# A mixture-of-experts router with its bias in PSUM and the eight-largest instruction in place of arithmetic on masks

## What was changed

- Bias: the PSUM bank of the second convolution has four slots for every row tile instead of three. ScalarE writes the bias into the fourth (`bias_set`) once the bank is free, TensorE waits for that ahead of the second convolution, and VectorE's one sum over four slots replaces sum and addition.
- Choice: seven `max` instructions (one for each tile of rows: the eight largest of ten, in order), then seven `max_index` instructions (the positions of these eight) replace both calls of `choose` and the step between them. One comparison makes both one-hot rows from the positions.
- Counts: `low_weights(0, 3, False)`, one product of three matmuls, moves from ahead of the counts to behind them. Six products (18 matmuls) stand between the second convolution and the counts where there were seven (21).
- Starts: the running sum is made with a leading zero, so `bst` is a view of it; the subtraction goes, and a memset is added ahead of the wait for the second convolution.
- Slots: `placed` and `slot` are made in two steps, for the first choice and for the second, and each increments `slot_done`. POOL waits for 1 ahead of the scatters 0 to 6 and for 2 ahead of 7 to 13, so a wait now stands in front of each scatter.

```diff
+        by_tap = ps[4][:, 2 * (KRC + 1) * E:(NT + 2) * (KRC + 1) * E].rearrange("p (i k e) -> p i k e", k=KRC + 1, e=E)
@@ POOL
-            pool.wait_ge(S("slot_done"), 1)
             for n in range(TOP * NT):
+                pool.wait_ge(S("slot_done"), n // NT + 1)
                 pool.indirect_dma_start(xs_dram, ...)
@@ TensorE
             pe.wait_ge(S("gelu_done"), 4)
+            pe.wait_ge(S("bias_set"), 1)
             for i in range(NT + 2):
-                a = i * KRC * E + 2 * E
-                taps = ps[4][:, a:a + 2 * KRC * E].rearrange("p (t x) -> p t x", x=2 * E)[:, :, 0:E]
+                a = (i * (KRC + 1) + KRC - 1) * E
+                taps = ps[4][:, a:a + KRC * KRC * E].rearrange("p (t x) -> p t x", x=KRC * E)[:, :, 0:E]
...
             low_weights(0, 0, False)
-            low_weights(0, 3, False)
...
             ins.then_inc(S("count_mm"), 1)
+            low_weights(0, 3, False)
             with_high(1, 1)
@@ ScalarE
+            act.wait_ge(S("h2_done"), len(LN_GROUPS))
+            A(by_tap[:, :, KRC, :], rows_s[:, R_RC2:R_RC2 + 1, 0:E].broadcast_to([P, NT, E]), ACT.Copy).then_inc(S("bias_set"), 1)
             high_part(0)
@@ VectorE
-            link(V.tensor_reduce(L[:], by_tap, AX.X, ALU.add))
-            link(V.tensor_tensor(L[:], L[:],
-                                 rows_s[:, R_RC2:R_RC2 + 1, 0:E].broadcast_to([P, NT, E]), ALU.add))
-            choose(0, L[:])
-            link(V.scalar_tensor_tensor(L2[:], pick[:, 0], NEG, L[:], ALU.mult, ALU.add))
-            choose(1, L2[:])
+            link(V.tensor_reduce(L[:], by_tap.rearrange("p i k e -> p i e k"), AX.X, ALU.add))
+            for i in range(NT):
+                ins = V.max(top8[:, i, :], L[:, i, :])
+            link(ins)
+            for i in range(NT):
+                ins = V.max_index(top8_e[:, i, :], top8[:, i, :], L[:, i, :])
+            link(ins)
+            numbers = iota[:, IOTA_B:IOTA_B + E].rearrange("p (k i e) -> p k i e", k=1, i=1).broadcast_to([P, TOP, NT, E])
+            chosen = top8_e[:, :, 0:TOP].rearrange("p i (k e) -> p k i e", e=1).broadcast_to([P, TOP, NT, E])
+            link(V.tensor_tensor(pick[:], numbers, chosen, ALU.is_equal))
             V.tensor_tensor(both[:, 0:NT, :], pick[:, 0], pick[:, 1], ALU.add).then_inc(S("both_done"), 1)
-            V.tensor_tensor(dm[:], best[:, 1, :], best[:, 0, :], ALU.subtract).then_inc(S("dm_done"), 1)
+            V.tensor_tensor(dm[:], top8[:, :, 1], top8[:, :, 0], ALU.subtract).then_inc(S("dm_done"), 1)
...
-            link(V.tensor_reduce(nblk[:], over[:], AX.X, ALU.add))
-            link(V.tensor_tensor_scan(bend[:], nblk[:], zero_s[:, 0:E], 0.0, ALU.add, ALU.add))
-            link(V.tensor_tensor(bst[:], bend[:], nblk[:], ALU.subtract))
+            link(V.tensor_reduce(nblk[:, 1:E + 1], over[:], AX.X, ALU.add))
+            link(V.tensor_tensor_scan(bends[:], nblk[:], zero_s[:, 0:E + 1], 0.0, ALU.add, ALU.add))
...
-            link(V.tensor_tensor(placed[:].rearrange("p k i e -> p k (i e)"), pick[:].rearrange("p k i e -> p k (i e)"),
-                                 place[:].rearrange("p (o i) e -> p o (i e)", o=1).broadcast_to([P, TOP, NT * E]), ALU.mult))
-            with nc.allow_low_precision(reason="whole numbers"):
-                V.tensor_reduce(slot[:], placed[:].rearrange("p k i e -> p (k i) e"), AX.X, ALU.add).then_inc(S("slot_done"), 1)
+            for k in range(TOP):
+                link(V.tensor_tensor(placed[:, k], pick[:, k], place[:], ALU.mult))
+                with nc.allow_low_precision(reason="whole numbers"):
+                    V.tensor_reduce(slot[:, k * NT:(k + 1) * NT], placed[:, k], AX.X, ALU.add).then_inc(S("slot_done"), 1)
```

More of the change, by code:

```diff
@@ L17 @@
 I32 = mybir.dt.int32
+U32 = mybir.dt.uint32
 ALU = mybir.AluOpType
@@ L227, in build @@
         L = sb("L", [P, NT, E])
-        L2 = sb("L2", [P, NT, E])
-        cand = sb("cand", [P, NT, E])
+        top8 = sb("top8", [P, NT, 8])
+        top8_e = sb("top8_e", [P, NT, 8], U32)
         pick = sb("pick", [P, TOP, NT, E])
         both = sb("both", [P, NT + 1, E], BF16)
-        best = sb("best", [P, TOP, NT])
-        first = sb("first", [P, TOP, NT])
         over = sb("over", [P, E, NT])
-        nblk = sb("nblk", [P, E])
-        bst = sb("bst", [P, E])
-        bend = sb("bend", [P, E])
+        nblk = sb("nblk", [P, E + 1])
+        bends = sb("bends", [P, E + 1])
+        bst, bend = bends[:, 0:E], bends[:, 1:E + 1]
         place = sb("place", [P, NT, E])
@@ L1305, in over_e @@
                 return ap.rearrange("p (i o) -> p i o", o=1).broadcast_to([P, NT, E])
[L1307 to L1314, removed]
-            dve.wait_ge(S("L_mm"), 1)
-            by_tap = ps[4][:, 2 * KRC * E:(NT + 2) * KRC * E].rearrange("p (i k e) -> p i e k", k=KRC, e=E)
-            link(V.tensor_reduce(L[:], by_tap, AX.X, ALU.add))
-            link(V.tensor_tensor(L[:], L[:],
-                                 rows_s[:, R_RC2:R_RC2 + 1, 0:E].broadcast_to([P, NT, E]), ALU.add))
-            choose(0, L[:])
-            link(V.scalar_tensor_tensor(L2[:], pick[:, 0], NEG, L[:], ALU.mult, ALU.add))
-            choose(1, L2[:])
+            link(V.memset(nblk[:, 0:1], 0.0))
+            dve.wait_ge(S("L_mm"), 1)
+            link(V.tensor_reduce(L[:], by_tap.rearrange("p i k e -> p i e k"), AX.X, ALU.add))
[8 more added lines that the diff above has]
+            link(V.tensor_tensor(pick[:], numbers, chosen, ALU.is_equal))
             V.tensor_tensor(both[:, 0:NT, :], pick[:, 0], pick[:, 1], ALU.add).then_inc(S("both_done"), 1)
-            V.tensor_tensor(dm[:], best[:, 1, :], best[:, 0, :], ALU.subtract).then_inc(S("dm_done"), 1)
+            V.tensor_tensor(dm[:], top8[:, :, 1], top8[:, :, 0], ALU.subtract).then_inc(S("dm_done"), 1)
             dve.wait_ge(S("count_mm"), 1)
@@ L1331, in _ @@
                                  iota[:, IOTA_P:IOTA_P + NT].rearrange("p (o k) -> p o k", o=1).broadcast_to([P, E, NT]), ALU.is_gt))
-            link(V.tensor_reduce(nblk[:], over[:], AX.X, ALU.add))
-            link(V.tensor_tensor_scan(bend[:], nblk[:], zero_s[:, 0:E], 0.0, ALU.add, ALU.add))
-            link(V.tensor_tensor(bst[:], bend[:], nblk[:], ALU.subtract))
-            link(V.scalar_tensor_tensor(place[:], bst[:].rearrange("p (o e) -> p o e", o=1).broadcast_to([P, NT, E]), float(P),
+            link(V.tensor_reduce(nblk[:, 1:E + 1], over[:], AX.X, ALU.add))
+            link(V.tensor_tensor_scan(bends[:], nblk[:], zero_s[:, 0:E + 1], 0.0, ALU.add, ALU.add))
+            link(V.scalar_tensor_tensor(place[:], bst.rearrange("p (o e) -> p o e", o=1).broadcast_to([P, NT, E]), float(P),
                                         counts[:, 0:NT, :], ALU.mult, ALU.add))
-            link(V.tensor_tensor(placed[:].rearrange("p k i e -> p k (i e)"), pick[:].rearrange("p k i e -> p k (i e)"),
-                                 place[:].rearrange("p (o i) e -> p o (i e)", o=1).broadcast_to([P, TOP, NT * E]), ALU.mult))
-            with nc.allow_low_precision(reason="whole numbers"):
-                V.tensor_reduce(slot[:], placed[:].rearrange("p k i e -> p (k i) e"), AX.X, ALU.add).then_inc(S("slot_done"), 1)
+            for k in range(TOP):
+                link(V.tensor_tensor(placed[:, k], pick[:, k], place[:], ALU.mult))
+                with nc.allow_low_precision(reason="whole numbers"):
+                    V.tensor_reduce(slot[:, k * NT:(k + 1) * NT], placed[:, k], AX.X, ALU.add).then_inc(S("slot_done"), 1)
             low_part(2)
@@ L1343, in _ @@
             V.tensor_tensor(wu12_l[:, 1], wu12[:, 1], wu_h[:, 2], ALU.subtract).then_inc(S("wu2_l"), 1)
-            link(V.tensor_tensor(past[:], bend[0:1].rearrange("p (o e) -> p o e", o=1).broadcast_to([1, NB, E]),
+            link(V.tensor_tensor(past[:], bend[0:1, :].rearrange("p (o e) -> p o e", o=1).broadcast_to([1, NB, E]),
                                  iota[0:1, IOTA_B:IOTA_B + NB].rearrange("p (j o) -> p j o", o=1).broadcast_to([1, NB, E]), ALU.is_le))
```

## What the kernel has to compute

```python
rc = conv1d_same(xt, rc_w1, rc_b1)            # 128 -> 128 channels, 3 taps
rc = jax.nn.gelu(rc, approximate=False)
rc = conv1d_same(rc, rc_w2, rc_b2)            # 128 -> 10 channels, 3 taps, with a bias
logits = jnp.transpose(rc, (0, 2, 1)).reshape(-1, E)      # (896, 10)
vals, idx = jax.lax.top_k(logits, K)          # K = 2
gv = jax.nn.softmax(vals, axis=-1)
gates = jnp.zeros((N, E), x.dtype).at[jnp.arange(N)[:, None], idx].set(gv)
h = jnp.einsum('nd,edh->enh', x2, e_w1) + e_b1[:, None, :]
h = jax.nn.elu(h)
eo = jnp.einsum('enh,ehd->end', h, e_w2) + e_b2[:, None, :]
y = jnp.einsum('end,ne->nd', eo, gates).reshape(B, T, d)
sh = conv1d_same(xt, sh_w1, sh_b1)            # the shared expert: 128 -> 512, 9 taps
sh = jax.nn.silu(sh)
sh = conv1d_same(sh, sh_w2, sh_b2)            # 512 -> 128
z = residual + y + sh                          # then a layer norm
```

## The kernel as it stood

| | |
|---|---|
| median of three runs | 160.81 us (160.63 to 161.34) |
| the profiled execution's own time | 160.29 us |
| its span, first to last instruction | 158.5 us |
| PE / PEld / DVE / ACT / POOL busy | 94% / 85% / 81% / 48% / 56% |
| mean granted TensorE clock | 0.993 |
| chain that ended last | PE 63%, POOL 13%, DVE 9%, DMA 7%, issue 4% |

### Profiler output for the unedited kernel

How to read it: one execution, slowest core, us unless ns; L and a number is a source line. 1 busy time by engine, 2 the same in 40 slices (tenths; PEclk the granted TensorE clock), 3 DMA queues, 4 the chain that set the end, 5 groups by cost and what they waited for, 6 DMA issues and landing times.

```text
span 158.5 us, 3075 instructions
## 1 busy us (share of the span) xinstructions
PE 148.8 (94%) x1015; PEld 134.2 (85%) x1015; DVE 128.5 (81%) x342; ACT 76.0 (48%) x200; POOL 88.0 (56%) x79
## 2 busy tenths in 40 slices
PE   7999879999998999999999999999999999999960
PEld 2799669999977638889999988999999999989730
DVE  0069999999998999879977766999999999892592
ACT  2324964220037778951044325777777777730030
POOL 3173899999999982003777711155544555551050
PEclk9999999999999999999999999999999999999997
DMA  5999999975960000000397129999899894001603
GB/s 165 282 418 397 280 214 278 210 72 99 188 110 4 0 0 4 0 0 0 76 346 271 63 69 285 385 408 378 293 328 299 277 345 163 33 33 32 221 0 116
DMA packets 19553, 28.30 MB, mean 179 GB/s; under 512 B 4838, under 2 KB 14193, under 8 KB 19538
## 3 DMA queue, kind: packets, MB, share of 16 engines
q1 hardware_dynamic: 16918, 21.42, 42.8%
q0 software_dynamic: 1696, 5.52, 14.5%
q10 hardware_dynamic: 924, 1.17, 2.6%
HBM read 19.67 MB, written 5.28 MB: 157 GB/s over the span
## 4 chain that ended last, share of the span: by engine, by line
PE 63%; POOL 13%; DVE 9%; DMA 7%; issue 4%; ACT 1%; SPq 0%; DVEq 0%; POOLq 0%
PE psum L623 14%; PE psum L740 13%; PE psum L752 13%; POOL xs_rows L495 8%; PE psum L531 4%; POOL prod L345 4%; PE psum L520 3%; PE psum L712 3%; DMA wring<-ys_rows 2%; DMA ys_rows<-yb,xid 2%; PE psum L554 2%; PE psum L727 2%; DVE stats L1147 2%; DVE raw L1285 1%; DMA xs_rows<-xT_s,slot 1%
## 5 line engine op out<-in xcount | busy, mean ns | idle before, releaser
L505 POOL DMA_INDIRECT ys_rows<-yb,xid x22 | 21.7, 986 | 25.5 <-ACT yb L1105 25.5
L1095 ACT ACTIVATE wu<-psum,wring 128x128 f32<-128x128 f32 x92 | 26.1, 369 | 11.4 <-PE psum L740 11.3
L1408 DVE SCALAR_TENSOR_TENSOR tb<-psum,wring,wu 128x128 f32<-128x128 f32 x92 | 25.9, 344 | 0.8
L752 PE MATMUL psum<-wring,tb 128*128 128x128 f32 x184 | 24.6, 277 | 0.0
L740 PE MATMUL psum<-xTb,wring 128*128 128x128 f32 x184 | 24.3, 275 | 0.0
L495 POOL DMA_INDIRECT xs_rows<-xT_s,slot x14 | 14.0, 998 | 17.2 <-DVE slot L1340 13.2
L740 PEld LDWEIGHTS psum<-xTb,wring 128*128 128x128 f32 x184 | 22.3, 192 | 0.5 <-issue 0.5
L752 PEld LDWEIGHTS psum<-wring,tb 128*128 128x128 f32 x184 | 22.4, 192 | 0.3
L623 PE MATMUL psum<-prod,ident_s 128*128 128x196 f32 (+1 forms) x120 | 21.6, 341 | 1.1 <-POOL prod L345 1.1
L623 PEld LDWEIGHTS psum<-prod,ident_s 128*128 128x128 f32 x120 | 21.1, 190 | 1.2 <-issue 1.2
L357 POOL TENSOR_TENSOR prod<-es,vt 128x3136 f32<-128x3136 f32 x3 | 19.4, 6461 | 0.2 <-ACT es L975 0.2
(11 more groups left out here) (182 smaller groups left out, 277.5 us busy)
## 6 DMA issues: line engine op xcount, KB each, us to landing
wring<-wexp SPq DMA_DIRECT2D x23, 514.0 KB, 5.1
wu<-raw POOLq DMA_DIRECT2D x2, 1536.0 KB, 11.7
raw<-wsh SPq DMA_DIRECT2D x2, 768.0 KB, 9.5
xs_rows<-zero_s SPq DMA_DIRECT2D x1, 1472.0 KB, 15.7
ys_rows<-zero_s SPq DMA_DIRECT2D x1, 896.0 KB, 17.4
xT_s<-xT SPq DMA_DIRECT2D x2, 384.0 KB, 5.6
wu<-wsh SPq DMA_DIRECT2D x1, 768.0 KB, 7.8
xb<-xs_rows SPq DMA_DIRECT2D x1, 585.0 KB, 6.6
```

What stands on the lines that cost most here:

```text
L505: pool.indirect_dma_start(ys_dram, bass.IndirectOffsetOnAxis(ap=xid[:, j:j + 1], axis=0), yb[:, j % NY, :], None)\
L752: ins = mm(ps[Y_BANK][:, 0:D], tb[:, j % NTT, c, :], wring[:, j % NR, W2 + c * P:W2 + (c + 1) * P], start=(c == 0), stop=(c == HC - 1))
L1095: ins = A(eb[:, j % NEB, c, :], ps[U_BANKS[j % NU]][:, c * P:(c + 1) * P], ACT.Exp, bias=wring[:, j % NR, B1 + c:B1 + c + 1])
L1408: ins = V.scalar_tensor_tensor(tb[:, j % NTT, c, :], ps[U_BANKS[j % NU]][:, c * P:(c + 1) * P], wring[:, j % NR, B1 + c:B1 + c + 1], eb[:, ...
```

## On the chip

Faster: a run takes 0.57% less time than it did.

The changed kernel takes 160.46 us (median of 20 runs, 159.37 to 162.63), the kernel before in the same comparison 161.34 us (20 runs): ratio 0.9943, 95% interval [0.9921, 0.9965], or 0.92 us with an interval of 0.56 to 1.27. (Executions over 1.5% above the fastest of their kernel, a slower state, are left out of the ratios, though not of the medians.) Two later comparisons of the same two kernels gave 0.9971 [0.9931, 1.0012] and 0.9932 [0.9908, 0.9956]. Weighted by the squares of their intervals the three make 0.9942, give or take 0.0015: 0.93 us, give or take 0.24. The forecast had the sign, the place and 0.4 us of it.

A forecast was written before the change was run, and what follows sets the result against it. The scatter path bounds the kernel, TensorE 0.2 us behind; only TensorE's stalls at the counts and first sorted block (0.2 us each) return, so 0.4 us: profiled 159.9, median 160.4 us, range 159.8 to 161.7.

The forecast's parts named there:

- The bound: Router to first sorted block: TensorE is the second bound, 0.2 us behind the scatters, and gains only its own stalls.
- The bias: Bias in PSUM: VectorE's sum over four slots takes 0.46 us and the addition goes, a gain of 0.19 us.
- The choice: Router on VectorE: maxima 0.63 us, searches 1.19 us, `both` ending at 69.49 us, 0.89 us earlier.
- Counts: TensorE behind 18 matmuls: counts at 69.77 us, 0.76 us earlier, and the 0.20 us stall goes.
- Slots: VectorE behind the counts: first seven columns of slots end at 71.68 us instead of 72.78.
- The landing: End of the scatter path: sorted rows land at 94.2 us instead of 95.10, at worst 94.8.
- The first block: TensorE's first sorted block: ready at 94.74 us with the rows there, so the block stage starts 0.4 us earlier.
- The third stall: Third block's transpose, 0.20 us of waiting for `xb`: gives nothing, as the first expert result is waited for next.
- The sum: Whole kernel: all moves by 0.4 us, profiled execution 160.29 to 159.9 us, median 160.4 us.
- Rival D: Scatters are the whole bound and the whole 1.1 us, or 0.9, arrive: 159.7 to 159.9 us; chance 0.09.
- B: Router's choice: the 14 instructions don't overlap, 3.15 us instead of 1.82, kernel slower at 161.6 to 162.0 us; chance 0.15.
- C: Searches cost 0.22 to 0.27 us each, both paths keep their old times: 160.7 to 161.1 us; chance 0.16.

The follow-up runs named there:

- e2: The kernel before with 13 of its 14 scatters, the last tile's second choice left out: ratio 0.9969 [0.9924, 1.0013] to the kernel before.
- e10: The changed kernel with a wait behind each of the seven maxima and seven searches: ratio 1.0033 [1.0006, 1.0059] to before, 1.7 us over the change.
- e1: The changed kernel run again with no edit: ratio 0.9971 [0.9931, 1.0012] to the kernel before.
- e3: The changed kernel with 13 of its 14 scatters, the last tile's second choice left out: ratio 0.9948 [0.9912, 0.9984] to the kernel before.
- e9: The changed kernel run once more with no edit, on another comparison: ratio 0.9932 [0.9908, 0.9956] to the kernel before.
- e12: The changed kernel with two products around the second convolution exchanged and VectorE's two big subtractions cut in two and three: ratio 0.9935 [0.9908, 0.9962] to before.

## Looking back

### Why the prediction was right, and where it was short

Times here are on the clock of the profile of before; those after are moved by the 0.16 us ahead of the convolution.

- **The bound.** That the chain of before overstates the scatters, and that TensorE stands 0.2 us behind them, held: 1.27 us off the scatters brought 0.27 in the stage (e2). Of the 0.4 us, 0.2 came from the counts as forecast (the eight matmuls ahead of the first block start 29.41 instead of 29.61 us behind the convolution), and 0.2 to 0.3 from the first block.
- **The bias.** 0.46 us forecast, 0.45 measured. ScalarE's copy took 0.21 us in idle time; the high part behind it was not later than VectorE let it be.
- **The choice.** Maxima 0.63 forecast, 0.59 measured; searches 1.19 and 1.10 (67.57 to 68.67 with the link). `both` ends at 69.40; forecast 69.49. Had each instruction waited for the one before, it would have been near e10, 1.6 us more. The prediction cited the Trainium skill ("VectorE: DVE Perf Modes", section "The DRAIN you can't avoid") for that rule alone. The same section adds that a next instruction which is not held starts earlier, and the traces agree with that: a maximum every 0.07 us beside a duration of 0.15. They do not agree with its remark that a semaphore behind each costs nothing extra: here 14 of them cost 1.6 us.
- **Counts** at 69.77, as forecast; the stall is gone.
- **Slots** at 71.69 (forecast 71.68), first scatter at 72.58 (72.6). The satisfied wait ahead of each scatter costs nothing: the gap stays at 0.30.
- **The landing** is the term of the scatter path that was mis-sized: 94.2 forecast, 94.8 at worst, 94.78 measured. The first scatter took 0.40 us more than before, beside VectorE's subtraction, where I had put 0.1 for one scatter more; the rest came between the last scatter and the load (27.19 - 26.56 = 0.63 us earlier at the end of the last scatter, 0.40 at the issue of the load). The forecast had the rows waiting for TensorE; in the profiled execution they were 0.16 us late instead (TensorE was ready at 94.62, 30.19 us behind the convolution as in e1 and e3). That it cost only 0.14 us at the weight load, and nothing in e1, is luck: the two happened to meet there.
- **The first block** at 94.76, in e1 and e9 at 94.62 and 94.69 (forecast 94.74), `block_down` at 99.64 (99.6 by the forecast's 0.4). The third stall gave nothing, as forecast: L753 waits for `tb` (0.18 us in the change, 0.31 in e1 and e3).
- **The sum** was short: 0.4 us forecast, 0.93 give or take 0.24 measured by the timed runs; the absolute 160.4 met 160.46 by luck, because the three runs shown of before (160.81) lay under the median of 20 (161.34), from which the same 0.4 us would have given 160.9. The step that failed is the reading of the stall at the first block as 0.2 us from one execution. Its landing was the earliest of four, and of all fourteen. With the mean of the four the wait is 0.6, the kernel before is ready for the block at 9.24 + 21.73 = 30.97 us behind the convolution and the change at 30.26 (mean of three), a difference of 0.7 us. That lies within the 0.56 to 1.27 us of the main comparison and at the lower edge of the weighted 0.93 give or take 0.24. With the mean of the fourteen it is 27.19 + 3.72 - 30.26 = 0.65 us, just under that edge. Either is worked out from profiled landings and not shown in timed runs. Whether the spread is the whole cause, and where the last 0.2 to 0.3 us are, stays open; the load of the input, which moved the executions of the change by up to 1.5 us ahead of the router, is one place that no run here excludes.
- **Rival D**, the scatters as the whole bound, is excluded by e2 and e3: a path shorter by 1.27 us brought 0.27 and 0.0 to 0.14 us in the stage. **B** and **C** fell with the price of the searches, which e10 shows to have been the right thing to fear.

### What to carry to other kernels

When two paths meet at one point, the chain of waits names the later and hides how near the other is. Read the idle time of the engine at the meeting point, for that is all that a shorter path can return, and read it in more than one execution when a DMA lands there: a wait on a transfer spreads by some tenths of a us (3.54 to 4.15 over fourteen executions) where the instructions repeat to 0.02.

A faster chain needs the engine that takes it up to be there: the exchange of one product with the counts cost nothing and brought the 0.4 to 0.5 us that the faster choice had made possible. Small instructions of one kind go in a row with one wait behind the last.

### What the runs showed of the hardware

- MAX8 over ten numbers on VectorE starts every 0.07 us when nothing is waited for (seven in 0.59), and every 0.21 us with a wait behind each (seven in 1.41). A position search is MATCH_VALUE_LOAD and FIND_INDEX8, together 0.14 to 0.16 us without waits and 0.28 with one behind each pair.
- An indirect scatter of 128 rows keeps POOL for 0.96 us and its gap is 0.30. Started beside a VectorE subtraction with two inputs in SBUF it takes longer by about as much as that still runs. First scatters: 0.68 us longer with 0.64 left to run (the change), 0.28 with 0.24 (before), 0.17 with 0.10 (e12). Second scatters of before and of the change: 0.27 with 0.36. This agrees with "SBUF — State Buffer" of the Trainium skill, section "SBUF: two separate sides", where a VectorE instruction with two SBUF inputs and a GpSimd one that reads SBUF hold a shared port for the whole instruction, in turn.
- A semaphore wait ahead of a scatter that is already satisfied adds nothing to the gap of 0.30 us (13 of them).
